# Attention scores by head on 32 array rows, with masked maxima by head and query tile

**Trace summary.** The page is one execution under the profiler, slowest core; times in us unless marked ns, Lnnn a source line. Parts: engine busy times, 40 slices in busy tenths (PEclk is TensorE's granted clock), DMA queues, the critical chain, the costliest instruction groups (busy, mean ns, idle before and its releaser), DMA issues.

```text
span 1242.7 us, 25307 instructions
## 1 busy us (share of the span) xinstructions
PE 1045.0 (84%) x6717; PEld 739.9 (60%) x6718; DVE 740.6 (60%) x1659; ACT 770.0 (62%) x1787; POOL 507.3 (41%) x922
## 2 busy tenths in 40 slices
PE   4648889999999999999997899999925683799990
PEld 3524445555555555555543788888823463799990
DVE  7757567666676776666763544434458891455545
ACT  3425767788787877887875455555536450566653
POOL 2038773333323323332324033333331477366663
PEclk9879999999999999999998999999976797899995
DMA  9941110000000000000012311111161111455526
GB/s 200 174 61 43 36 39 4 2 0 0 0 0 0 0 0 0 0 0 0 1 34 103 99 48 44 43 47 43 32 190 36 54 52 52 125 141 140 141 75 203
DMA packets 77048, 70.18 MB, mean 56 GB/s; under 512 B 8428, under 2 KB 63480, under 8 KB 76982
## 3 DMA queue, kind: packets, MB, share of 16 engines
q1 hardware_dynamic: 67462, 52.09, 17.8%
q0 software_dynamic: 8864, 16.94, 4.1%
q10 hardware_dynamic: 656, 0.34, 0.1%
HBM read 40.40 MB, written 30.31 MB: 57 GB/s over the span
## 4 chain that ended last, share of the span: by engine, by line
PE 66%; POOL 11%; ACT 6%; DMA 5%; issue 5%; DVE 4%; SPq 2%; ACTq 0%; POOLq 0%
PE psum L1473 11%; PE psum L1454 10%; PE psum L1414 10%; POOL sorted_rows L1596 8%; PE psum L1358 6%; PE psum L1315 5%; PE psum L1230 3%; PE psum L1437 3%; DMA bias_rows<-bias_p 3%; PE psum L1232 3%; PE psum L1231 3%; ACT pT L1139 2%; PE psum L1304 2%; ACT kz L1107 2%; PE psum L1417 2%
## 5 line engine op out<-in xcount | busy, mean ns | idle before, releaser
L810 DVE TENSOR_REDUCE mpart<-psum 128x4 f32<-128x512 f32 x576 | 364.0, 686 | 181.7 <-PE psum L1417 104.2
L1139 ACT ACTIVATE pT<-psum 128x512 f32<-128x512 f32 (+3 forms) x768 | 338.5, 500 | 132.4 <-PE psum L1473 125.2
L1473 PE MATMUL psum<-qm,kz 128*128 128x512 f32 (+2 forms) x768 | 289.5, 406 | 9.6 <-ACT pT L1139 8.6
L1680 POOL TENSOR_SCALAR_AFFINE_SELECT pT<-pT 128x128 f32<-128x128 f32 x512 | 150.3, 304 | 338.8 <-ACT pT L1139 333.3
L1414 PE MATMUL psum<-kz,qs 128*128 128x512 f32 x576 | 236.3, 425 | 20.0 <-ACT qs L1110 17.3
L1473 PEld LDWEIGHTS psum<-qm,kz 128*128 128x128 f32 x768 | 140.4, 191 | 75.9 <-ACT pT L1139 58.2
L1454 PE MATMUL psum<-pT,Vs 128*32 128x512 f32 (+3 forms) x1536 | 164.5, 500 | 16.6 <-POOL pT L1680 16.5
L1414 PEld LDWEIGHTS psum<-kz,qs 128*128 128x128 f32 x576 | 107.8, 189 | 116.7 <-DVE mpart L810 80.3
L1596 POOL DMA_INDIRECT sorted_rows<-rows,slot_i x128 | 126.2, 986 | 81.8 <-issue 36.2
L1618 POOL DMA_INDIRECT expert_rows<-yo,destf x71 | 68.9, 970 | 159.4 <-ACT yo L1012 154.2
L1628 POOL DMA_INDIRECT expert_rows<-pyo,destf x78 | 92.8, 1189 | 62.3 <-DVE pyo L734 47.7
(11 more groups left out here) (218 smaller groups left out, 1774.1 us busy)
## 6 DMA issues: line engine op xcount, KB each, us to landing
praw<-in_w SPq DMA_DIRECT2D x39, 256.0 KB
yback<-expert_rows SPq DMA_DIRECT2D x16, 512.0 KB, 7.4
sorted_rows<-pad_rows SPq DMA_DIRECT2D x1, 5070.0 KB, 59.2
px<-sorted_rows SPq DMA_DIRECT2D x39, 130.0 KB, 3.1
sorted_rows<-pad_rows SPq DMA_DIRECT2D x1, 4615.0 KB, 29.9
xg<-sorted_rows SPq DMA_DIRECT2D x71, 65.0 KB, 1.8
wst<-in_W SPq DMA_DIRECT2D x4, 1024.0 KB, 6.6
xres<-in_x SPq DMA_DIRECT2D x4, 512.0 KB, 8.5
```

The source lines that it names most:

```text
L810: nc.vector.reduce_max(mpart[:, :, i, jt], psum[:, bank, :].rearrange("p (j k) -> p j k", j=HPG), AX).then_inc(sem("ring_vec"), 1)
L1139: nc.scalar.activation(pT[:, (g % 4) * HPG + j, 0:width], psum[:, bank, skip:skip + width], ACT.Exp, scale=HD ** -0.5).then_inc(sem("exp_d ...
L1473: nc.tensor.matmul(psum[:, 4 + (NB * n + u) % SCORES, 0:width + skip], kz[n % 2][:, j, jt * P:(jt + 1) * P], qm[n % 2][:, q0 - skip:q0 + w ...
L1680: nc.gpsimd.affine_select(out=blk, in_=blk, compare_op=ALU.is_ge, fill=0.0, base=0, pattern=[[1, P]], channel_multiplier=-1).then_inc(sem( ...
```

**Old kernel.**

| what | value |
|---|---|
| time, median of 3 runs | 1239.27 us (1237.41 to 1239.34) |
| the profiled execution's own time | 1244.88 us |
| its span | 1242.7 us |
| busy: PE / PEld / DVE / ACT / POOL | 1045.0 / 739.9 / 740.6 / 770.0 / 507.3 us |
| mean granted TensorE clock | 0.938 |
| attention, from the first pass A to the last pass B | about 80 to 685 us of the span |
| VectorE add of a 128x512 tile with a PSUM operand, in a later stage (L693) | 688 ns each |

**Task.**

```python
xn = _layernorm(x)
q = split_heads(lora_linear(xn, wq, aq, bq))      # B=4, heads=16, S=1024, head_dim=8, float32
k = split_heads(lora_linear(xn, wk, ak, bk))
v = split_heads(lora_linear(xn, wv, av, bv))
scores = jnp.einsum('bhqd,bhkd->bhqk', q, k) / jnp.sqrt(jnp.float32(HEAD_DIM))
scores = jnp.where(causal, scores, -jnp.inf)
attn = jax.nn.softmax(scores, axis=-1)
ctx = jnp.einsum('bhqk,bhkd->bhqd', attn, v)
x = x + lora_linear(ctx.transpose(0, 2, 1, 3).reshape(B, S, D), wo, ao, bo) + ffn(xn)
```

**Modification.**

- Keys: one plain copy of the transposed key stack (`kT`, 1024 columns) in place of four copies with zeroed rows (`kz`, 4096 columns). A head's product now takes the head's 32 rows of queries and keys, so it uses 32 rows of the array, in pass A and pass B.
- Pass A: 32 units, one for each query tile and head, with (i + 1) * 128 keys. Up to 512 keys are one matmul of at least 256 columns, above that two. The ring is two slots of two banks in place of four of one bank.
- Mask: no matmul of the mask into PSUM for diagonal tiles; VectorE adds a `causal` tile and takes the maximum in one `tensor_tensor_reduce`, which writes the masked scores to a scratch tile.
- Maxima: the last reduction over key tiles is gone; negation and split are done in two halves of the queries.
- Order: pass A stands at score tiles 9 to 55, over the boundary of the iteration (a unit at 48 or later goes into the next one). The head of a unit is chosen by the head of the score tile near it. k and q come as one unit of 1024 columns each.

```diff
+        kT = [at(f"kT{i}", Z + 16384 * i, [SEQ], F32R) for i in range(2)]
-        kz = [at(f"kz{i}", Z + 16384 * i, [HPG, SEQ], F32R) for i in range(2)]
...
-        RING, SCORES, OUT = 4, 3, 7
+        SLOTS, SCORES, OUT = 2, 3, 7
...
+        def a_columns(i):
+
+            keys = (i + 1) * P
+            if keys <= CHUNK:
+                return 0, [(0, max(keys, 256), 0)]
+            first = keys - max(keys - CHUNK, 256)
+            return CHUNK - first, [(0, first, CHUNK - first), (first, keys - first, CHUNK)]
+
+        A_FIRST, A_SPAN = 9, 46
+
+        def a_places():
+
+            cost = [150 + (i + 1) * P for i in range(TPB)]
+            total, before, placed = HPG * sum(cost), 0, []
+            for i in range(TPB):
+                heads = list(range(HPG))
+                while heads:
+                    u = A_FIRST + A_SPAN * before // total
+                    j = min(heads, key=lambda j: ((u + 2 - j) % HPG not in (0, 3), (u + 2 - j) % HPG))
+                    heads.remove(j)
+                    placed.append((u, ("A", i, j)))
+                    before += cost[i]
+            return placed
...
             if n >= 0:
+                units += [(u - NB, w) for u, w in A_UNITS if u >= NB]
+                units += [(11, ("m", 1)), (27, ("o", 0))]
+            if n >= 0 and n + 1 < NIT:
+                units.append((2, ("k", 0)))
+            if n >= 1:
+                units.append((7, ("o", 1)))
+            if n + 1 < NIT:
+                units += [(u, w) for u, w in A_UNITS if u < NB]
+                units.append((32, ("m", 0)))
+            if n + 2 < NIT:
+                units.append((38, ("q", 0)))
...
-                        nc.vector.reduce_max(mpart[:, :, i, jt], psum[:, bank, :].rearrange("p (j k) -> p j k", j=HPG),
-                                             AX).then_inc(sem("ring_vec"), 1)
+                        nc.vector.tensor_tensor_reduce(
+                            masked[PLACE[w] % 2][:, 0:keys], slot(index, a_columns(i)[0], keys), causal[:, SEQ - keys:SEQ],
+                            1.0, -BIG, ALU.add, ALU.max, mall[:, j, i:i + 1]).then_inc(sem("ring_vec"), 1)
...
-                    for j in range(HPG):
-                        last = nc.scalar.activation(kz[m % 2][:, j, r], psum[:, bank, :], ACT.Copy,
-                                                    scale=cst[:, C_HEAD + j:C_HEAD + j + 1])
+                    last = nc.scalar.copy(kT[(n + 1) % 2][:], slot(index, 0, SEQ))
...
-                    last = nc.tensor.matmul(psum[:, bank, :], qs[m % 2][:, i * P:(i + 1) * P],
-                                            kz[m % 2][:, :, jt * P:(jt + 1) * P], start=True, stop=(i != jt))
-                    if i == jt:
-                        last = nc.tensor.matmul(psum[:, bank, :], ident_b[:],
-                                                mask_b[:].unsqueeze(1).to_broadcast([P, HPG, P]),
-                                                start=False, stop=True)
+                    r = slice(32 * j, 32 * j + 32)
+                    for k0, size, at_ in a_columns(i)[1]:
+                        last = nc.tensor.matmul(slot(index, at_, size), qs[m % 2][r, i * P:(i + 1) * P],
+                                                kT[m % 2][r, k0:k0 + size], start=True, stop=True)
...
-                                         kz[n % 2][:, j, jt * P:(jt + 1) * P],
-                                         qm[n % 2][:, q0 - skip:q0 + width],
+                                         kT[n % 2][32 * j:32 * j + 32, jt * P:(jt + 1) * P],
+                                         qm[n % 2][32 * j:32 * j + 32, q0 - skip:q0 + width],
```

More of the change, by code:

```diff
@@ L117, in program @@
         cst = keep("cst", [C_END])
-        ident_b = keep("ident_b", [P], BF16)
-        mask_b = keep("mask_b", [P], BF16)
         ones_b = keep("ones_b", [P], BF16)
@@ L142, in program @@
         mall = keep("mall", [HPG, TPB])
-        mpart = keep("mpart", [HPG, TPB, TPB])
         recip = keep("recip", [2, TPC, HPG])
@@ L148, in program @@
         prio = cst[:, C_PRIO:C_PRIO + EXPERTS]
-        kz = [at(f"kz{i}", Z + 16384 * i, [HPG, SEQ], F32R) for i in range(2)]
+        kT = [at(f"kT{i}", Z + 16384 * i, [SEQ], F32R) for i in range(2)]
+        masked = [at(f"masked{i}", Z + 20480 + 4096 * i, [SEQ]) for i in range(2)]
+        causal = at("causal", Z + 159744, [SEQ])
         QK = at("QK", Z + 32768, [2, NIT, TPB * HPG, HD])
@@ L195, in program @@
         W2s = at("W2s", Z + 81920, [EXPERTS * FC * D])
-        wst = [at(f"wst{i}", Z + 98304 + 8192 * i, [4 * FF]) for i in range(2)]
+        wst = [at(f"wst{i}", Z + 106496 - 8192 * i, [4 * FF]) for i in range(2)]
         class TileBufs:
@@ L275, in program @@
         DIAG = [g for g, (h, jt) in enumerate(GROUPED) if P * jt >= CHUNK * h]
-        A_END = 37
         def b_columns(g):
@@ L283, in b_columns @@
             return q0, width, max(256 - width, 0)
-        def ring_units(n):
[L287 to L308, removed]
+        def a_columns(i):
[4 more added lines that the diff above has]
+            return CHUNK - first, [(0, first, CHUNK - first), (first, keys - first, CHUNK)]
@@ new lines, in program @@
+        A_UNITS = a_places()
+        def ring_units(n):
+            units = []
+            if n >= 0:
+                units += [(u - NB, w) for u, w in A_UNITS if u >= NB]
[9 more added lines that the diff above has]
+                units.append((38, ("q", 0)))
+            return sorted(units, key=lambda x: x[0])
@@ L310, in program @@
         by_vector = ("A", "o")
-        FRONT = [(0, ("k", 0)), (0, ("q", 0)), (0, ("q", 1))]
+        FRONT = [(0, ("k", 0)), (0, ("q", 0))]
         BACK = [(0, ("o", 1))]
@@ L348, in program, with slot @@
         PER_SCA = PER_ALL - PER_VEC
-        assert 2 * PER_ALL % RING == 0 and NB % SCORES == 0 and NGROUPED % 4 == 0
+        assert 2 * PER_ALL % SLOTS == 0 and NB % SCORES == 0 and NGROUPED % 4 == 0
         assert len(ring_units(1)) == PER_ALL and len(ring_units(NIT - 3)) == PER_ALL
+        def slot(index, first, size):
+            start = 2 * CHUNK * (index % SLOTS) + first
+            return psum[:].rearrange("p b c -> p (b c)")[:, start:start + size]
         def upto(n, name):
@@ L484, in _ @@
             sp.dma_start(bz[0:3, :], bias_rows).then_inc(sem("bz_in"), 16)
-            sp.wait_ge(sem("ring_full"), all_upto(NIT - 2, ("m", 1)))
+            sp.wait_ge(sem("ring_full"), all_upto(NIT - 2, ("k", 0)))
             for n in range(4):
                 src = (W1, W3)[n // 2].rearrange("e d f -> d e f")[:, 4 * (n % 2):4 * (n % 2) + 4, :]
+                if n == 1:
+                    sp.wait_ge(sem("ring_full"), all_upto(NIT - 1, ("m", 1)))
                 if n >= 2:
@@ L788, in _ @@
             leave(4, NCH)
-            nc.vector.tensor_copy(ident_b[:], ident)
             nc.vector.tensor_copy(ones_b[:], cst[:, C_ONES:C_ONES + P])
-            nc.vector.tensor_copy(mask_b[:], cst[:, C_MASK:C_MASK + P]).then_inc(sem("bf_consts"), 1)
             v.wait_ge(sem("qkv_sca"), TT // 2)
@@ L801, in body @@
                 for u, w in ring_units(n):
-                    bank = cn.all % RING
-                    idx = cn.all + 1
+                    index, idx = cn.all, cn.all + 1
                     cn.add(w)
@@ L806, in body @@
                         continue
+                    if w[0] == "A" and cn.vec > 2:
+                        wait(v, "ring_vec", cn.vec - 2, PER_VEC, turn)
                     wait(v, "ring_full", idx, PER_ALL, turn)
+                    if turn is not None and w[0] == "A":
+                        v.sem_inc(sem("vec_waited"), 1)
                     if w[0] == "A":
-                        _, i, jt = w
-                        nc.vector.reduce_max(mpart[:, :, i, jt], psum[:, bank, :].rearrange("p (j k) -> p j k", j=HPG),
-                                             AX).then_inc(sem("ring_vec"), 1)
+                        _, i, j = w
+                        keys = (i + 1) * P
+                        nc.vector.tensor_tensor_reduce(
+                            masked[PLACE[w] % 2][:, 0:keys], slot(index, a_columns(i)[0], keys), causal[:, SEQ - keys:SEQ],
+                            1.0, -BIG, ALU.add, ALU.max, mall[:, j, i:i + 1]).then_inc(sem("ring_vec"), 1)
+                        if w == LAST[0]:
+                            maxima(n + 1, 0, cn, turn)
+                        if w == LAST[1]:
+                            maxima(n, 1, cn, turn)
@@ L812, in body @@
                     else:
-                        output_unit(v, n - w[1], turn, w[1], bank)
+                        output_unit(v, n - w[1], turn, w[1], index)
                         if n == NIT - 1:
                             (weights_hi_lo if w[1] == 1 else weights_hi)()
[L816 to L826, removed]
+            PLACE = {w: k for k, (_, w) in enumerate(A_UNITS)}
@@ new lines, in _, with maxima @@
```

(107 more changed lines are left out.)

**Forecast.** VectorE, at 25 to 27 us, was to be the floor of a 30 to 30.5 us iteration; 13 iterations saving 69 us, the first two perhaps 3 each and the start 4 made 79 us off: 1160 us, between 1120 and 1210.

**Outcome.** Change in run time: +21.2%.

The kernel became slower: 1500.14 us (median of 4 runs, 1496.10 to 1512.63) against 1239.30 us, a ratio of 1.212 with a 95% interval of 1.204 to 1.219. That is 261 us more, where 79 us less was forecast. The profiled execution has a span of 1498.1 us.

The account below looks back on a forecast made before the run.

Parts of the forecast that it names:

- The step that failed: TensorE in the attention: a 512-column matmul starts every 0.23 to 0.24 us, the spacing used to price its savings.
- the strongest way to the slower side: VectorE's fused add and maximum at half rate: about 43 us an iteration, kernel near 1350 us; slower overall, chance 0.10.
- Pass A's columns: TensorE, pass A: cut from 36 x 512 to 18,944 columns, 1.6 us less an iteration.
- the eight mask products: TensorE in the attention: removing eight mask matmuls saves about 1.9 us an iteration.
- The ring: Pass A's ring: two slots in place of four leave some waits, inside 30 to 30.5 us an iteration.
- The hole at the iteration's end: VectorE's wait for pass A at the iteration's end: spreading pass A over the boundary takes away its 5 us.
- VectorE and ScalarE: Attention: VectorE becomes the floor at 25 to 27 us an iteration; ScalarE loses 4.8 us of copies, gains about 1.
- Overlap of row groups: TensorE: products of passes A and B side by side on other array rows free more time; only some counted on.

Follow-up runs that it names:

- the twins: The kernel after with all heads computing the first head's scores: all score products on array rows 0 to 31, 1621.23 us, or over all 128 rows, 1335.78 us.

**Why the prediction was wrong.**

**The main cause.** The change was forecast to save 79 us and cost 261 us. TensorE's granted clock fell from 1.00 to 0.57 to 0.62 in the attention, because the score products use 32 array rows in place of 128. Two kernels with the same instructions, in which all heads compute one head's scores, one with every score product on rows 0 to 31 and one with all 128 rows, took 1621.2 (one run) and 1335.8 us, at clocks of 0.53 to 0.57 and 0.98 from 400 to 600 us. The kernel before took 1242.1 and 1243.3 us beside them. Going by kernels that differ in one thing at a time (the pair of the rows also in that all heads compute one head's scores), the 261 us split so: with the ring put back to four one-bank slots, and the smaller units that go with them, the kernel takes 1426.6 us (one run) in place of 1500.1, which is 74 us for the ring; the same kernel with its products over 128 rows takes 1254.0 us, which is 173 us for the rows, the overlap of row groups already counted in; and 11 to 15 us are left to all else, the new order, the masked maxima and the lighter key stack together. The order in which parts are undone shifts these figures somewhat: with two slots, four key stacks and the overlap the rows cost 144 us, without the overlap 285 us.

**The step that failed: TensorE's columns were counted at 0.23 us for 512 of them, whatever the rows.** By that count an iteration of 35.56 us was to fall to 30 to 30.5 us; it took 54.0 us on average over six, and 58 us where it ran wholly at 1.2 GHz. The prediction took the spacing of 128-row products and treated the rows only as a chance of overlap. The rows of the kernel before held nothing on 32-row products, and the clock stood in no term and not in the strongest way to the slower side. The range, 1120 to 1210 us, had no room for it.

**Pass A's columns: the wrong sign.** Pass A, which finds the row maxima of the next iteration, was said to shrink from 36 x 512 to 18,944 columns and save 1.6 us. But 36 x 512 is 18,432, so it grows by 512 columns, about 0.2 us more by the same spacing, and with the masks its 44 products become 48. Only the eight mask products, about 1.9 us, were there to be saved, 1.7 us an iteration in place of 3.5.

**The ring: right in kind, too small.** The sum had "some waits" for two slots in place of four, inside 30 to 30.5 us an iteration. At the full clock, 128 rows and two slots the iteration took 42.67 us, and 37.14 us with four, against 35.56 us of the kernel before. A likely reason, argued and not shown by a wait: a slot that holds up to 1024 keys is taken from the first matmul into it to the end of a reduction of 1.2 us, and with two of these TensorE's program stops in front of a full ring, with pass B's products behind it.

**The hole at the iteration's end: closed, and nothing won.** VectorE's idle time of about 5 us there was to go by spreading pass A (the row maxima) over the boundary. The kernel before had it, as the longest of these waits from 400 to 600 us:

```profile
DVE mpart L810 <- PE psum L1417: 34.4, 18, 5.0
```

With a full clock and four slots no wait of VectorE in the same 200 us was longer than 2.6 us, and still the iteration was no shorter than before, 37.14 against 35.56 us: VectorE had 28.8 us of work in it. Its idle time is spread over short waits for TensorE. Each engine has spare time and the iteration stays longer than any engine's work.

**VectorE and ScalarE: right in size, wrong as the floor.** The fused addition and maximum took 690 ns for 512 elements against 686 for the plain reduction, and 1223 ns for 1024. VectorE had 26.3 us of work an iteration, forecast as 25 to 27; ScalarE went from 28.4 to 25.2. The prediction had VectorE set the pace; it was busy 45% of an iteration of 58 us, and TensorE set it. The way named for a slower kernel, a fused instruction at half the rate, did not occur.

**Overlap of row groups: right that it exists.** Products of the two passes on other rows start 0.01 us apart in the trace. With all on the same rows the kernel took 121 us more (1621.2 against 1500.1 us). The Trainium skill, page "TensorE: Matmul & The Clock Gate", section "Why this matters for your kernels", says that one product on 32 rows takes as long as one on 128 and that only running them together pays. The traces agree: at the lower clock a 512-column product is 0.79 us long on 32 rows and 0.80 on 128, and the overlap gave the 121 us. It came at 1.2 GHz, where a 512-column product is 0.79 us long against 0.39, and gives back less than the clock takes.

**What stays open.** Whether 32-row products dense enough to overlap all the time, four at once, would hold the clock up was not tried; here 142 of 538 score products from 300 to 600 us had the next one start within 0.06 us. Why the engine's clock follows the rows was not shown either, only that it does: nothing but the rows differed in the twins (and a scale in one copy on ScalarE).

**What to carry to other kernels.**

Rows of the array that hold zeros may be paying for the clock. Before products are narrowed to their useful rows, read the granted clock of a kernel that already runs such products, and price the stage at 1.2 GHz as well: the overlap must win more than that. And count ring slots, not only banks: four small slots became two large ones in the same four banks, with larger units to fill them, and that cost 74 to 82 us.

**What the runs showed of the hardware.**

- A TensorE that is busy 99.5% of the time by the profile ran at a granted clock of 0.53 to 0.57 when its score products used 32 rows, and one that was busy 88% ran at 0.98 with 128 rows.
- In the kernel before with pass A's score products left on 128 rows and pass B's put on 32, PE was busy 100% at 0.81 to 0.88. Products of 32 and 128 rows in turns started 0.42 us apart at the full clock and 0.72 us at the lower one, with 512 columns in the first of each pair, against 0.23 us between products of the same rows at the full clock. With this mix alone the kernel took 1570.8 us (one run), more than with both passes narrowed.
